# A two-reading graph layer with a slice mixer: nine ring slots in the first reading, mixer weights by way of DRAM, tiles between half units

## The diff under test

- The ring has nine slots in the first reading (four in a new tensor `late`) and five in the second. The mixer's weights go where the four slots were, so in the first reading they are turned early, in rows 0 and 1 of the blocks, through four buffers, stored to DRAM, and read back in one transfer at the start of the second reading. The part of `late` that holds them has 7776 values of 4 bytes in each of 128 partitions, 3.98 MB.
- TensorE's order is kept matmul by matmul; in the first reading it runs one unit behind, and a row's diagonal units follow the first unit of the next row.
- Input rows are normalised in the row of blocks that they belong to, statistics and scaling apart.
- In the second reading the steps of a tile come after half units too. The tile's normalisation moves from VectorE to ScalarE, one step ahead, with a shift and a scale made per half block; turned tiles alternate between two PSUM banks, so the accumulators of the second reading use three.
- The stores of the slice weights move from GpSimd's queue to SyncE's. The diagonal's additions become one instruction for a piece. `HELD` is empty before and after.

```diff
 SLOTS = 5
+MORE = 4
 TURNED = 3
 HELD = ()
+LEAD = 2
+WEIGHTS = 17
+W_FROM = 9
+STORED = 13
 AHEAD_OF_LAST = 2
...
+        self.slots, self.start = SLOTS + MORE, 0
+    def shorten(self):
+        self.slots, self.start = SLOTS, self.n
     def piece(self, kind, K, h, r, J, unit):
-        slot = self.n % SLOTS
+        slot = (self.n - self.start) % self.slots
...
+class TensorOrder:
+    def __init__(self):
+        self.items, self.waiting, self.m = [], [], 0
+    def matmul(self, u, w):
+        self.items.append(("matmul", u, w))
+        if w == NW - 1:
+            u.m = self.m
+            self.m += 1
+    def contract(self):
+        u = self.waiting.pop(0)
+        for w in range(NW):
+            self.matmul(u, w)
+    def free(self, u):
+        while u is not None and u.m is None:
+            self.contract()
+    def degrees(self, K, weights):
+        self.items.append(("degrees", K, weights))
...
     for K in range(blocks):
-        skip = K + 1 if K in HELD else K
         last = K + 1 if K in HELD else K
-        sums = [("N", h, r, J) for J in range(skip + 1, blocks) for h in range(2) for r in range(2)]
+        sums = [("N", h, r, J) for J in range(last + 1, blocks) for h in range(2) for r in range(2)]
         below = [("C", h, J) for J in range(K) for h in range(2)]
         keep = [("H", h, K + 1) for h in range(2)] if K in HELD else []
-        row, diagonal = [], []
-        for item in sums[:2] + spread(below + keep, sums[2:]) + [("C", h, K) for h in range(2)]:
+        row, diagonal, held = [], [], []
+        for item in sums[:LEAD] + spread(keep + below, sums[LEAD:]) + [("C", h, K) for h in range(2)]:
+            if K <= 1:
+                while weights < WEIGHTS and W_FROM + 2 * weights < ring.n:
+                    order.items.append(("weight", weights, K - 1))
+                    weights += 1
             if item[0] == "N":
                 _, h, r, J = item
                 row.append((None, [ring.piece("N", K, h, r, J, None)]))
@@ -117,49 +164,45 @@
             u = Unit(K, h, J, J == 0, J == last, (2 * K + h) % 4)
             row.append(ring.unit(u))
             if kind == "H":
-                u.buf = ("held", h)
-                held.setdefault(K, []).append(u)
+                take(u, ("held", h))
+                held.append(u)
             else:
-                u.buf = ("turned", seq % TURNED)
+                take(u, ("turned", seq % TURNED))
                 seq += 1
-                if J == K:
-                    diagonal.append(u)
-                else:
-                    order.append(u)
-            u.buf_before = buf_user.get(u.buf)
-            buf_user[u.buf] = u
+            order.free(u.buf_before)
+            if J < K:
+                order.waiting.append(u)
+                order.waiting += carried
+                carried = []
+            elif J == K:
+                diagonal.append(u)
+            while len(order.waiting) > 1:
+                order.contract()
         first.append(row)
-        if K == blocks - 2:
-            carried = diagonal
-            order.append(("degrees", K))
-            continue
-        if K == blocks - 1:
-            at = next(i for i, o in enumerate(order) if o in row_units(row))
-            order[at + 1:at + 1] = held.get(K - 2, []) + carried
-        order.append(("degrees", K))
-        if K < blocks - 1:
-            order += held.get(K - 1, []) + diagonal
-    third = {b for b in range(TURNED)} - {u.buf[1] for u in diagonal}
+        order.degrees(K, weights)
+        if held_before:
+            order.waiting += held_before
+            while order.waiting:
+                order.contract()
+        carried = diagonal
+        held_before = held
...
+    ring.shorten()
     for f in range(2, 2 * blocks):
         I, h = block_of(f, blocks), f % 2
         start = I + 2 if I in HELD else I + 1
         for J in range(start, blocks):
-            u = Unit(I, h, J, J == start, J == blocks - 1, (f + 2) % 4)
+            u = Unit(I, h, J, J == start, J == blocks - 1, (f - 2) % 3)
+            i = len(second)
             second.append((f, *ring.unit(u)))
-            i = len(second) - 1
-            u.buf = ("turned", min(third) if i == 0 else (i + seq) % 2)
-            u.buf_before = buf_user.get(u.buf)
-            buf_user[u.buf] = u
+            take(u, ("turned", (i + seq) % 2))
             if i == 1:
-                order += diagonal
-            order.append(u)
-    m = 0
-    for o in order:
-        if isinstance(o, Unit):
-            o.m = m
-            m += 1
-    return first, second, order, m, diagonal[-1].m + 1
+                order.waiting += carried
+            order.waiting.append(u)
+            while order.waiting:
+                order.contract()
+    return first, second, order, diagonal[-1].m + 1
...
+    tile_steps = [[] for _ in range(2 * U2)]
     for k in range(IN_STEP):
-        tile_steps[STEP0 + k * (U2 - STEP0) // IN_STEP].append(k)
+        tile_steps[2 * STEP0 + k * 2 * (U2 - STEP0) // IN_STEP].append(k)
...
+        LATE_SIZE = 2 * NW * HB
+        late = sb("late", [P, LATE_SIZE])
+        late_dram = nc.dram_tensor("late_dram", [P, LATE_SIZE], F32, kind="Internal").ap()
+        kept = store[:, 6 * NW * D:6 * NW * D + 2 * NW * HB].rearrange("p (h w n) -> p h w n", h=2, w=NW)
+        def slot_of(p):
+            if p.slot < SLOTS:
+                return raw[:, p.slot, :]
+            return late[:, (p.slot - SLOTS) * UP * WC:(p.slot - SLOTS + 1) * UP * WC]
...
+        w_raw = [support(J).rearrange("p (a t) d -> p a (t d)", a=2)[:, i] for J in (2, 4) for i in range(2)]
+        w_out = [support(J).rearrange("p (a t) d -> p a (t d)", a=2)[:, i] for J in (3, 5) for i in range(2)]
...
+        xT = (bank_a, acc[3])
...
             def load_w(u):
                 kind, src, k, _ = units[u]
-                if u >= 2:
-                    sp.wait_ge(c_filled, u)
-                dst = w_raw[0:k, u % 2, :]
+                if u >= 4:
+                    sp.wait_ge(c_filled, u - 2)
+                dst = w_raw[u % 4][0:k, :]
                 if kind == "fx":
                     dst = dst.rearrange("p (t d) -> p t d", t=T4)
-                sp.dma_start(dst, src).then_inc(w_landed[u % 2], 16)
+                sp.dma_start(dst, src).then_inc(w_landed[u % 4], 16)
+            def store_w(u):
+                k, dst = units[u][2], units[u][3]
+                sp.wait_ge(c_copied, u + 2)
+                sp.dma_start(dst, w_out[u % 4].rearrange("p (t k) -> p t k", t=T4)[:, :, 0:k]).then_inc(w_stored[u % 4], 16)
...
+            def store_sw(q):
+                wait_step(sp, sw_done, "weights", q)
+                sp.dma_start(sw_dram[q * P:(q + 1) * P, :], sw[:, q % 2, :]).then_inc(sw_out[q % 2], 16)
...
+            sp.dma_start(late[:, 0:W_SIZE], late_dram[:, 0:W_SIZE]).then_inc(w_back, 16)
+            work = [(last_unit[f - 2] + 3, 0, f) for f in range(2, FB)]
+            work += [(j // 2 + 5, 1, k) for j in range(2 * U2) for k in tile_steps[j]]
+            for _, kind, k in sorted(work):
+                if kind == 0:
+                    load_x(k)
+                elif k < LATE:
+                    store_sw(k)
...
+            def weight(w, K):
+                k = units[w][2]
+                pe.wait_ge(w_landed[w % 4], 16 * (w // 4 + 1))
+                if w >= 1:
+                    pe.wait_ge(c_copied, w + 1)
+                if K >= 0:
+                    wait_step(pe, deg_a, "sqrt", K)
                 for t in range(T4):
-                    ins = pe.transpose(bank_c[0:cols, t * P:t * P + k], src(t), ident[0:k, 0:k])
+                    ins = pe.transpose(bank_d[:, t * P:t * P + k], w_raw[w % 4][0:k, t * P:(t + 1) * P], ident[0:k, 0:k])
                 ins.then_inc(c_filled, 1)
...
-                    if k >= 1:
-                        pe.wait_ge(xtl_done, k)
-                    pe.transpose(bank_a[:, 0:P], xn[:, k % XN, :], ident[:, :]).then_inc(xt_done, 1)
+                    if k >= 2:
+                        pe.wait_ge(xtl_done, k - 1)
+                    elif k == 1:
+                        pe.wait_ge(fin_sums, 2)
+                    pe.transpose(xT[k % 2][:, 0:P], xn[:, k % XN, :], ident[:, :]).then_inc(xt_done, 1)
                 q = k - 1
                 if 0 <= q < TILES:
                     if q >= 1:
                         wait_step(pe, sm_done, "bias", q - 1)
-                    else:
-                        pe.wait_ge(c_copied, 1 + len(units))
                     pe.wait_ge(xtl_done, q + 1)
-                    pe.matmul(bank_c[:, :], xnT_hi, W_log_hi[:, :], start=True, stop=False, skip_group_check=True)
-                    pe.matmul(bank_c[:, :], xnT_lo, W_log_hi[:, :], start=False, stop=False, skip_group_check=True)
-                    pe.matmul(bank_c[:, :], xnT_hi, W_log_lo[:, :], start=False, stop=True, skip_group_check=True)\
+                    hi, lo = xnT_hi[q % 2], xnT_lo[q % 2]
...
+                for _, v, w in order:
```

(179 more changed lines are left out.)

292 lines of the change are left out of this document (153 added, 139 removed).

## What the kernel has to compute

```python
# graph layer, on x = layernorm(x)
A_hat = adj + eye(N)
d = sum(A_hat, axis=1) ** -0.5
x = x + relu((d[:, None] * A_hat * d[None, :]) @ (x @ W.T))
# slice layer, on xl = layernorm(x); 8 heads, 64 slices
fx = xl @ W_fx.T + b_fx;  xm = xl @ W_x.T + b_x
sw = softmax((xm @ W_slice.T + b_slice) / temp)      # [N, 8, 64]
st = einsum("nhc,nhg->hgc", fx, sw) / (sum_n(sw) + 1e-5)
ot = mixer(st)                                       # 64 tokens: in_w, conv, scan, gate, hy_out_w
x = x + einsum("hgc,nhg->nhc", ot, sw) @ out_w.T + out_b
```

## Where the time went without the edit

| what | value |
|---|---|
| median of 3 runs | 1654.49 us |
| profiled execution, its own time | 1655.15 us |
| its span | 1653.0 us |
| TensorE busy | 1219.0 us (74%) |
| VectorE busy | 1189.4 us (72%) |
| GpSimd busy | 946.2 us (57%) |
| ScalarE busy | 679.2 us (41%) |
| DMA over the span | 438.68 MB, mean 265 GB/s |

### Profiler output for the unedited kernel

One profiled execution on the slowest core, in us unless ns is written; L12 is line 12 of the kernel. 1 busy time (PEld: TensorE's weight loads), 2 busy tenths in 40 slices (PEclk: granted clock), 3 DMA queues, 4 the chain that ended last, 5 costly groups with the idle time before them and its releaser, 6 DMA issues.

```text
span 1653.0 us, 13935 instructions
## 1 busy us (share of the span) xinstructions
PE 1219.0 (74%) x3170; PEld 589.4 (36%) x3170; DVE 1189.4 (72%) x1702; ACT 679.2 (41%) x2897; POOL 946.2 (57%) x1266
## 2 busy tenths in 40 slices
PE   1005243477587598598899789898898989896698
PEld 1002021233233243343344344444444444442454
DVE  4566575766867888798699579786868768675644
ACT  2444444544544555455555013433333333335111
POOL 1022312434536465577487558999999899875001
PEclk9998667778799699799899899999999999998589
DMA  8999999999999999999799768887888788794455
GB/s 281 410 313 327 328 316 317 312 300 339 316 293 321 304 294 312 293 290 292 211 292 292 220 196 240 245 248 238 267 251 247 231 250 251 224 265 118 91 134 146
DMA packets 240435, 438.68 MB, mean 265 GB/s; under 512 B 88264, under 2 KB 138568, under 8 KB 240352
## 3 DMA queue, kind: packets, MB, share of 16 engines
q0 software_dynamic: 153472, 288.45, 59.5%
q1 hardware_dynamic: 86880, 149.35, 27.5%
HBM read 415.69 MB, written 20.97 MB: 264 GB/s over the span
## 4 chain that ended last, share of the span: by engine, by line
PE 38%; DVE 22%; DMA 22%; POOL 10%; issue 5%; ACT 2%; SPq 1%; DVEq 0%; ACTq 0%; POOLq 0%
PE acc L608 25%; DMA raw<-in_adj 22%; DVE turned L953 9%; POOL raw L1383 8%; PE acc L808 4%; DVE part_c L973 3%; PE bank_ab L695 3%; DVE part_n L959 2%; DVE raw L969 1%; DVE store L992 1%; ACT bank_ab L831 1%; PE bank_c L688 1%; PE bank_c L690 1%; PE bank_c L689 1%; DVE turned L1157 1%
## 5 line engine op out<-in xcount | busy, mean ns | idle before, releaser
L1383 POOL DMA_DIRECT2D raw<-in_adj x1024 | 726.4, 716 | 506.9 <-DVE part_n L959 232.3
L608 PE MATMUL acc<-turned,store 128*128 128x512 f32 x2048 | 942.4, 618 | 91.0 <-DVE turned L953 79.8
L953 DVE STREAM_TRANSPOSE turned<-raw 128x2048 f32<-128x2048 f32 x256 | 583.9, 2297 | 135.4 <-PE acc L608 128.9
L608 PEld LDWEIGHTS acc<-turned,store 128*128 128x128 f32 x2048 | 405.6, 200 | 605.7 <-issue 522.8
L831 ACT ACTIVATE bank_ab<-raw 128x256 f32<-128x256 f32 x576 | 213.9, 371 | 266.6 <-DMA raw<-in_adj 183.2
L885 ACT ACTIVATE turned<-turned,neg_mx 128x64 f32<-128x64 f32 x512 | 170.6, 336 | 190.0 <-POOL turned L1429 189.6
L973 DVE TENSOR_REDUCE part_c<-raw 128x3 f32<-128x768 f32 x144 | 135.6, 942 | 92.4 <-DMA raw<-in_adj 91.3
L959 DVE TENSOR_REDUCE part_n<-raw 128x1 f32<-128x1024 f32 x112 | 132.2, 1208 | 76.5 <-DMA raw<-in_adj 76.5
L825 ACT ACTIVATE bank_ab<-raw 128x1024 f32<-128x1024 f32 x112 | 114.8, 1025 | 93.0 <-DMA raw<-in_adj 88.5
L638 PE MATMUL bank_d<-mid,row_st 128*128 128x4 f32 x32 | 8.1, 359 | 178.7 <-DVE nat L1023 178.7
L831 ACT ACTIVATION_READ_ACCUMULATOR bank_ab<-raw 128x1 f32 x576 | 107.5, 187 | 0.0
(11 more groups left out here) (220 smaller groups left out, 926.3 us busy)
## 6 DMA issues: line engine op xcount, KB each, us to landing
raw<-in_adj POOLq DMA_DIRECT2D x1024, 256.0 KB, 6.3
raw<-in_adj SPq DMA_DIRECT2D x112, 1024.0 KB, 9.6
raw<-sw_dram SPq DMA_DIRECT2D x64, 256.0 KB, 6.9
sw_dram<-turned POOLq DMA_DIRECT2D x56, 256.0 KB, 4.6
store<-in_x SPq DMA_DIRECT2D x32, 128.0 KB, 5.8
x_in<-in_x SPq DMA_DIRECT2D x16, 256.0 KB, 4.3
out_x<-turned POOLq DMA_DIRECT2D x16, 256.0 KB, 4.4
x_in<-in_L_ffn_hy_in_w SPq DMA_DIRECT2D x9, 256.0 KB, 4.8
```

The costliest lines, as they stand in the source:

```text
L608: ins = pe.matmul(acc[b][:, :], sup[:, u.J * NW + w, :], columns(u)[:, w, :], start=(u.first and w == 0), stop=(u.last and w == NW - 1), s ...
L953: dve.transpose(columns(u)[:, :, p.r * PR:(p.r + 1) * PR].rearrange("p w (u q) -> p u w q", q=Q), raw[:, p.slot, :].rearrange("p (u w q) - ...
L1383: pool.dma_start(raw[Q * a:Q * (a + 1), p.slot, :], src).then_inc(g_in[p.slot], 16)
```

## A guess before measuring

Bound by adjacency transfers up to about 899 us, then by TensorE: 1654.5 - 9 (slots less stores) - 36 (second reading) - 3 (last tiles) = 1606 us, called 1604 for the early contraction order; range 1572 to 1637 us.

## Measured

The kernel now needs 0.64% more time.

The changed kernel takes 1665.74 us (median of four runs, 1665.15 to 1670.3) against 1655.42 us for the kernel before on the same chip: ratio 1.0064, 95% interval 1.0038 to 1.009. It is slower by 0.64%; forecast were 1604 us and a range of 1572 to 1637 us. The kernel before, timed again beside the experiments, took 1657.42 us and 1654.74 us, so times of different experiments compare to about 3 us.

What follows compares the result with a forecast made beforehand.

Steps and rivals of the forecast that it cites:

- What bounds the kernel: Whole kernel: adjacency transfers bind up to about 899 us, DMA share 0.94 to 1.03; behind that TensorE sets the end.
- early contraction order: First reading: TensorE's new order may give a little more; the forecast went from 1606 to 1604 us.
- The strongest rival: Saturated transfers, 12 us of stores, 40.8 us turned into other waits: about 1668 us; slower by over 0.5% had chance 0.06.
- stores of the mixer weights: First reading: 3.98 MB stored while transfers are the limit, about 12 us lost; nothing waits for the read back.
- Nine slots: First reading: queues run further ahead, 20 us counted of up to some 30; net of the stores about 8 to 10.
- Second reading: TensorE's 40.8 us wait on VectorE's normalisation goes almost wholly with ScalarE one tile ahead and two banks: 36 us gained.
- the last tiles: End of the kernel: finer steps and the double bank shorten them by perhaps 3 us.
- VectorE and GpSimd: VectorE loses 40.6 us of work, GpSimd 31.2 us of store issue and 14.8 of waits; neither should become the next limit.

## Looking back

### Why the prediction was wrong

The main cause. The change reorders TensorE in the first reading so that the degree matmuls of a row of blocks, which wait for all sums of that row, stand ahead of the last unit left of the diagonal. That unit holds one of three turned buffers during the wait, and the two diagonal units hold the others; VectorE, in order, stops at the next unit; ring slots are not released; the transfers starve; and 16 matmuls are left over for behind the wait. With this order alone put back the kernel took 1620.83 us against 1665.74 us, so the order costs 45 us and all the rest of the change brings 35 us, where some 50 were forecast for all of it. The same order alone in the kernel before cost 74 us, part of it through the mixer weights that wait along; the three last rows, without weights, got 23 us longer.

1. **What bounds the kernel: right only in part.** The forecast named the transfers up to about 899 us and TensorE behind. In the changed kernel there is a third limit: the hand-over between rows of blocks. It could be read before: in the kernel before, VectorE already waits 14.22 us for TensorE early in row 7.

```profile
812.62 2.31 DVE L953 STREAM_TRANSPOSE turned<-raw 128x2048 f32<-128x2048 f32 x1 [14.22 <-PE acc L608]
```

   Until the sums end VectorE waits 192.5 us for transfers of the matrix and 19.8 us for TensorE in the kernel before, 111.0 and 122.0 us in the changed one, and 112.2 and 82.7 us with the order put back. In a changed schedule the question "what stands behind a wait for a whole row?" comes first.

2. **The order: the step that failed, and decided the sign.** The forecast said that the early contraction order "may give a little more". It read the new plan as a finer and later one and never followed a row to its end, where the plan leaves one unit waiting. It was put down as a small gain; it is 45 us of loss.

3. **The strongest rival came near the time by luck.** It said 1668 us: transfers saturated at a share of 0.94, stores of the mixer weights that cost 12 us, and waits for other engines in place of the 40.8 us. The transfers were not saturated: between 200 and 350 us they moved 338 GB/s at a share of 1.03, against 312 GB/s at 0.95. With the weights' traffic cut to one partition the kernel gained about 5 us, read back included. The third part did come about, though not through the half units (item 5). The loss through the order is not in it.

4. **Nine slots: right in direction, too small in this kernel.** Counted were 20 us less 12 us for the stores. Five slots in place of nine in the changed kernel cost 72 us, nearly all of it in VectorE's waits for transfers (179.0 against 111.0 us). The gain does not come where it was counted first: between 60 and 200 us five slots move 379 GB/s and nine 376. The sum had priced only the idle DMA share of the early stretches; that the slots pay from 200 us on because they keep transfers going through stalls is argued from these waits, and no run shows it by itself. With the order put back the sums of the first reading end at 889.4 us and not 920.4 us, 31 us earlier, stores included. Other parts of the change are in these 31 us too, and the slots' share of them was not measured.

5. **Second reading: the other step that failed; the wait was put down to the wrong thing.** TensorE waited 40.8 us on VectorE's normalisation; the forecast took 36 us off for moving it. From the first half block to the last the changed kernel takes 532.5 us against 540.1 us: 7.6 us gained. Between 960 and 1480 us all of TensorE's waits come to 36.6 us, where they were 42.1. The 3 us counted for the last tiles did not come either: from the last half block to the end it is 153.7 us against 154.0. The normalisation was only the last instruction that TensorE waits for in VectorE's step of a tile. Two of TensorE's waits in the kernel before, from its timeline:

```profile
976.65 0.48 PE L680 MATMUL bank_ab<-ident,store 128*128 128x128 f32 x1 [6.19 <-DVE store L1173]
...
1048.96 0.48 PE L680 MATMUL bank_ab<-ident,store 128*128 128x128 f32 x1 [5.49 <-DVE store L1173]
```

   and one in the changed kernel, with VectorE ahead of it:

```profile
1292.26 2.31 DVE L1082 STREAM_TRANSPOSE turned<-raw 128x2048 f32<-128x2048 f32 x1 [1.21 <-PE acc L711]
...
1294.49 0.25 DVE L1292 TENSOR_TENSOR xnT<-bank_ab,xnT 128x128 fp32r<-128x128 f32 x1
1294.67 0.68 DVE L1299 TENSOR_TENSOR turned<-bank_c,b_log 128x512 f32<-128x512 f32 x1
...
1295.40 0.50 PE L797 MATMUL bank_c<-W_log_hi,xnT 128*128 128x512 f32 x1 [3.14 <-DVE turned L1299]
```

   The waits of the kernel before are few and long: 7 of 9 take 4.8 to 6.5 us, 70 to 80 us apart. 60 tiles behind 53 units make 7 units with two steps of a tile behind them. TensorE cannot take the second tile until VectorE has done its step for the first, and that stands behind a transpose of 2.31 us which starts only when TensorE ends a unit. With the normalisation gone the wait appears on another instruction of the step, the bias add, as the two lines at 1294.67 and 1295.40 show. Spacing the steps a whole unit apart (53 tiles there, seven more in the tail) took these waits from 25.3 to 5.3 us and 22 us off the time. Steps behind whole units only, with the same 60 tiles, left their sum at 24.6 us.

6. **VectorE and GpSimd: less work, as forecast, and of little use.** Both lost work (1135.9 against 1189.4 us, 914.2 against 946.2 us), but TensorE's waits for VectorE hung on when its steps came, not on how much it had to do.

What stays open: how much of the 45 us a different buffer count would give back; what nine slots bring once the order is put back; and how the diagonal units, now behind the first unit of the next row, fare by themselves. With the order put back VectorE still waits 13.7 to 15.3 us once in each of rows 4 to 7, which the kernel before does in row 7 alone, the one row where it too defers them. None of this was tried.

### What to carry to other kernels

Before an in-order engine waits for a sum over a whole stage, let it finish everything that is already loaded: a unit parked behind that wait holds its buffer and stops the engines and transfers upstream for as long as the wait lasts. When a wait is booked on one instruction of another engine's step, count the waits and compare the count with the schedule: here few, long and regular waits came from two steps that lay too close, and moving one instruction elsewhere mostly renamed them. Do not judge a deeper ring by the mean idle share of the transfers alone: here that priced four slots at 20 us, and without them the changed kernel took 72 us longer. When two kernels are compared in a stretch, take the same piece of work in both and not the same microseconds.

### What the runs showed of the hardware that was not expected

Transfers of 1 KB and 4 KB rows together averaged 376 GB/s from 60 to 200 us in the changed kernel, at a DMA share of 1.05, and 379 GB/s with five slots, against 336 GB/s in the kernel before, also with five: nine slots in place of five did not raise that rate. What did was not tried. The weights' 8 MB of extra traffic would take 21 to 24 us alone at 376 to 336 GB/s, an estimate; without it the kernel took about 5 us less.
